# Weight dequantization in two alternating buffer sets, two chunks after each q tile of the attention

### Which function is being tuned?

```python
def dequant4bit(q, scale):
    return (q.astype(jnp.float32) - 7.5) * jnp.repeat(scale, BLOCK, axis=1)

x = x + _layernorm(attn(_layernorm(x)))      # D 2048, 16 heads of 128, softmax over 4096 keys
w_up = dequant4bit(w_up_q, w_up_scale).T     # w_up_q (8192, 2048)
y1 = x1 @ w_up + b_up + x1 @ w_up_lora_a @ w_up_lora_b
x2 = jax.nn.relu(y1)
w_down = dequant4bit(w_down_q, w_down_scale).T
y2 = x2 @ w_down + b_down + x2 @ w_down_lora_a @ w_down_lora_b
x = x + _layernorm(y2)
```

### Which lines change?

Every buffer of the dequantization exists twice, each set with semaphores of its own. A chunk waits for the store of the chunk two places earlier. Two chunks are emitted behind each q tile, where eight were emitted behind each head. The buffers are allocated at the start of the attention stage and freed at its end.

```diff
-    iqb5 = p5b.enter_context(nc.sbuf_tensor("iqb5", [128, C.D], I32))
...
+    iqb5 = [p5b.enter_context(nc.sbuf_tensor(f"iqb5_{i}", [128, C.D], I32)) for i in range(2)]
+    scb5 = [p5b.enter_context(nc.sbuf_tensor(f"scb5_{i}", [128, C.D // 64], F32)) for i in range(2)]
+    sbc5 = [p5b.enter_context(nc.sbuf_tensor(f"sbc5_{i}", [128, C.D], F32)) for i in range(2)]
+    dqb5 = [p5b.enter_context(nc.sbuf_tensor(f"dqb5_{i}", [128, C.D], BF16)) for i in range(2)]
...
-            if dq_state["last_store"]:
-                P.wait("g", fds[0], dq_state["last_store"])
-                P.wait("v", fds[0], dq_state["last_store"])
+            p = i % 2
+            if i - 2 in dq_state["store"]:
+                P.wait("g", fds[p], dq_state["store"][i - 2])
+                P.wait("v", fds[p], dq_state["store"][i - 2])
             if kind == "up":
-                P.dma("g", iqb5[:], wupq[rc * 128:(rc + 1) * 128, :], sem=fdl[0])
-                ds = P.dma("g", scb5[:], wups[rc * 128:(rc + 1) * 128, :], sem=fdl[0])
-                P.wait("v", fdl[0], ds)
+                P.dma("g", iqb5[p][:], wupq[rc * 128:(rc + 1) * 128, :], sem=fdl[p])
+                ds = P.dma("g", scb5[p][:], wups[rc * 128:(rc + 1) * 128, :], sem=fdl[p])
+                P.wait("v", fdl[p], ds)
...
             ctx_evac_done[qtglob] = P.ein("v", lambda e, cpar=cpar, h=h, qs=qs: e.tensor_tensor(
                 ctxT[h][:, qs], ps_c[cpar][:], linv_bc[cpar][:], ALU.mult), "vE")
             qtglob += 1
+            emit_dequant(2)
         P.inc("hD", 1)
         P.em("t", lambda e: e.nop().then_inc(P.sem["hD"], 1))
-        emit_dequant(8)
...
+    emit_dequant(len(dq_chunks))
     p3ps.close()
     p3.close()
+    p5b.close()
     P.barrier()
...
-    emit_dequant(len(dq_chunks))
-    p5b.close()
     P.barrier()
```

More of the change, by code:

```diff
@@ L283, in build_nc @@
         return nc, P, st
-    p5b = ExitStack()
-    iqb5 = p5b.enter_context(nc.sbuf_tensor("iqb5", [128, C.D], I32))
[L287 to L302, removed]
-            if dq_state["last_store"]:
-                P.wait("g", fds[0], dq_state["last_store"])
-                P.wait("v", fds[0], dq_state["last_store"])
-            if kind == "up":
-                P.dma("g", iqb5[:], wupq[rc * 128:(rc + 1) * 128, :], sem=fdl[0])
-                ds = P.dma("g", scb5[:], wups[rc * 128:(rc + 1) * 128, :], sem=fdl[0])
-                P.wait("v", fdl[0], ds)
[L310 to L334, removed]
@@ L537, in build_nc @@
             for h in range(C.NH)]
+    p5b = ExitStack()
+    iqb5 = [p5b.enter_context(nc.sbuf_tensor(f"iqb5_{i}", [128, C.D], I32)) for i in range(2)]
+    scb5 = [p5b.enter_context(nc.sbuf_tensor(f"scb5_{i}", [128, C.D // 64], F32)) for i in range(2)]
+    sbc5 = [p5b.enter_context(nc.sbuf_tensor(f"sbc5_{i}", [128, C.D], F32)) for i in range(2)]
+    dqb5 = [p5b.enter_context(nc.sbuf_tensor(f"dqb5_{i}", [128, C.D], BF16)) for i in range(2)]
+    P.mksem("vD")
+    fdl = P.fam("fdl", 2)
+    fds = P.fam("fds", 2)
@@ new lines, in build_nc, with emit_dequant, dqc, dqc2 @@
+    dq_chunks = [("up", rc) for rc in range(C.HC)] + [("dn", hc) for hc in range(C.HC)]
+    dq_state = {"i": 0, "store": {}, "deq": {}}
+    def emit_dequant(n):
+        for _ in range(n):
+            i = dq_state["i"]
+            if i >= len(dq_chunks):
+                return
+            dq_state["i"] = i + 1
+            kind, rc = dq_chunks[i]
+            p = i % 2
+            if i - 2 in dq_state["store"]:
+                P.wait("g", fds[p], dq_state["store"][i - 2])
+                P.wait("v", fds[p], dq_state["store"][i - 2])
+            if kind == "up":
+                P.dma("g", iqb5[p][:], wupq[rc * 128:(rc + 1) * 128, :], sem=fdl[p])
+                ds = P.dma("g", scb5[p][:], wups[rc * 128:(rc + 1) * 128, :], sem=fdl[p])
+                P.wait("v", fdl[p], ds)
+                def dqc(e, p=p):
+                    q3 = iqb5[p][:].rearrange("p (c d) -> p c d", d=64)
+                    o3 = dqb5[p][:].rearrange("p (c d) -> p c d", d=64)
+                    s3 = scb5[p][:].rearrange("p (c d) -> p c d", d=1).broadcast_to(
+                        [128, C.D // 64, 64])
+                    e.scalar_tensor_tensor(o3, q3, -7.5, s3, ALU.add, ALU.mult)
+                    return e.drain()
+                dq_state["deq"][i] = P.ein("v", dqc, "vD")
+                P.wait("y", "vD", dq_state["deq"][i])
+                dq_state["store"][i] = P.dma(
+                    "y", wup_deq_d[rc * 128:(rc + 1) * 128, :], dqb5[p][:], sem=fds[p])
+            else:
+                P.dma("g", iqb5[p][:], wdnq_t[rc * 128:(rc + 1) * 128, :], sem=fdl[p])
+                P.dma("g", sbc5[p][0:64, :],
+                      wdnsc_t[2 * rc:2 * rc + 1, :].broadcast_to([64, C.D]), sem=fdl[p])
+                ds = P.dma("g", sbc5[p][64:128, :],
+                           wdnsc_t[2 * rc + 1:2 * rc + 2, :].broadcast_to([64, C.D]), sem=fdl[p])
+                P.wait("v", fdl[p], ds)
+                def dqc2(e, p=p):
+                    e.scalar_tensor_tensor(dqb5[p][:], iqb5[p][:], -7.5, sbc5[p][:],
+                                           ALU.add, ALU.mult)
+                    return e.drain()
+                dq_state["deq"][i] = P.ein("v", dqc2, "vD")
+                P.wait("y", "vD", dq_state["deq"][i])
+                dq_state["store"][i] = P.dma(
+                    "y", wdn_deq_d[rc * 128:(rc + 1) * 128, :], dqb5[p][:], sem=fds[p])
```

### Where does the old version spend its time?

One profiled execution on the slowest core, in us unless ns is written; L12 is line 12 of the kernel. 1 busy time (PEld: TensorE's weight loads), 2 busy tenths in 40 slices (PEclk: granted clock), 3 DMA queues, 4 the chain that ended last, 5 costly groups with the idle time before them and its releaser, 6 DMA issues.

```text
span 7630.0 us, 60948 instructions; the slowest of 8 cores (7547.5 to 7630.0 us)
## 1 busy us (share of the span) xinstructions
PE 4966.2 (65%) x21121; PEld 1799.1 (24%) x21121; DVE 1711.6 (22%) x2419; ACT 1461.5 (19%) x1556; POOL 859.6 (11%) x1533
## 2 busy tenths in 40 slices
PE   0499696956666555455553440665999977987980
PEld 0144342411111111111110000222444433433430
DVE  6377111722222222111111111451000000000005
ACT  0011000124444333333332220000111110000000
POOL 0111111110111111101111100000111120011000
PEclk9999898978888777777776775887999998998995
DMA  7733535222233333444444445325222233233227
GB/s 235 142 73 68 107 74 95 71 38 88 88 102 103 103 107 101 122 105 107 112 114 103 117 114 134 117 110 111 70 68 68 67 83 111 82 104 122 81 84 263
DMA packets 672700, 794.60 MB, mean 104 GB/s; under 512 B 495824, under 2 KB 562384, under 8 KB 632832
## 3 DMA queue, kind: packets, MB, share of 16 engines
q0 software_dynamic: 122512, 480.19, 22.3%
q1 hardware_dynamic: 549888, 310.51, 16.0%
HBM read 497.39 MB, written 218.24 MB: 94 GB/s over the span
## 4 chain that ended last, share of the span: by engine, by line
PE 53%; DMA 24%; DVE 9%; another core or an unknown queue 4%; issue 3%; SPq 3%; POOL 3%; ACT 1%; DVEq 1%; POOLq 0%; ACTq 0%
PE pqk L425 15%; PE pu L811 12%; PE pd L901 12%; DMA sbc<-wdnsc_t 9%; DMA scb<-wups 4%; SPq L98 3%; PE ps_s L593 2%; PE ps_l L619 2%; DMA wdn_deq_d<-dqb 2%; DMA wup_deq_d<-dqb 2%; PE po L706 2%; DVE dqb L329 2%; DVE dqb L315 2%; PE ps_c L615 2%
## 5 line engine op out<-in xcount | busy, mean ns | idle before, releaser
L611 ACT ACTIVATE pbuf<-ps_s,bexp_all 128x1024 bf16<-128x1024 f32 x1024 | 1135.8, 1116 | 1805.4 <-PE ps_s L595 1804.9
L425 PE MATMUL pqk<-wfull,ltb 128*128 128x512 bf16 x5120 | 1112.5, 381 | 449.2 <-DMA bias_bc<-kb_r 302.5
L593 PE MATMUL ps_s<-qtb,ktb 128*128 128x512 bf16 x1024 | 409.4, 400 | 1326.5 <-DVE ctxT L638 1242.4
L901 PE MATMUL pd<-wd_sl,h2h 128*128 128x512 bf16 x4096 | 898.3, 383 | 65.2 <-DVE y2b L919 63.1
L811 PE MATMUL pu<-lt,wu_sl 128*128 128x512 bf16 x4096 | 928.4, 380 | 1.0 <-DVE xa_sb L784 1.0
L425 PEld LDWEIGHTS pqk<-wfull,ltb 128*128 128x128 bf16 x5120 | 502.4, 98 | 1058.8 <-issue 459.4
L901 PEld LDWEIGHTS pd<-wd_sl,h2h 128*128 128x128 bf16 x4096 | 403.2, 99 | 560.2 <-issue 86.2
L593 PEld LDWEIGHTS ps_s<-qtb,ktb 128*128 128x128 bf16 x1024 | 98.9, 97 | 1766.1 <-issue 1760.4
L811 PEld LDWEIGHTS pu<-lt,wu_sl 128*128 128x128 bf16 x4096 | 379.6, 98 | 482.3 <-issue 59.3
L706 PE MATMUL po<-wo_sb,ctxT 128*128 128x512 bf16 x1024 | 250.5, 410 | 322.8 <-DMA ob_bc<-ob_r 195.8
L615 PE MATMUL ps_c<-pbuf,vtb 128*128 128x512 bf16 x1024 | 392.7, 383 | 81.1 <-ACT pbuf L611 80.1
(11 more groups left out here) (113 smaller groups left out, 3109.8 us busy)
## 6 DMA issues: line engine op xcount, KB each, us to landing
iqb<-wupq POOLq DMA_DIRECT2D x64, 1024.0 KB, 5.0
iqb<-wdnq_t POOLq DMA_DIRECT2D x64, 1024.0 KB, 6.8
sbc<-wdnsc_t POOLq DMA_DIRECT2D x128, 512.0 KB, 9.7
wd_sl<-wdn_deq_d SPq DMA_DIRECT2D x512, 128.0 KB, 2.2
xb<-x_full SPq DMA_DIRECT2D x32, 1024.0 KB, 8.2
wup_deq_d<-dqb SPq DMA_DIRECT2D x64, 512.0 KB, 2.6
wdn_deq_d<-dqb SPq DMA_DIRECT2D x64, 512.0 KB, 2.6
h_d<-h2b POOLq DMA_DIRECT2D x256, 128.0 KB, 2.1
```

The costliest lines, as they stand in the source:

```text
L425: last = e.matmul(pp[:], ltb[lp][:, dc * 512 + t1 * 128: dc * 512 + (t1 + 1) * 128], wfull[:, dc * C.D + og * 512: dc * C.D + (og + 1) * 512],
L593: e.matmul(ps_s[sp][:, 0:512], ktb[hb][:, (2 * i) * 128:(2 * i + 1) * 128], qtb[hb][:, qs], start=True, stop=True)
L611: P.ein("s", lambda e, sp=sp, h=h: e.activation(pbuf[sp][:], ps_s[sp][:], AF.Exp, bias=bexp_all[:, h:h + 1], scale=1.0), "sE")
L901: last = e.matmul(pd[ti][:], h2h[:, hc * TH + ti * 128: hc * TH + (ti + 1) * 128], wd_sl[wp][:], start=first, stop=False)
```

### What were the times without the change?

| what | before |
|---|---|
| time, median of 2 runs (lowest to highest) | 8232.95 us (8216.46 to 8249.44) |
| the profiled execution's own time | 7632.1 us |
| its span (slowest core; all cores 7547.5 to 7630.0) | 7630.0 us |
| mean granted TensorE clock of that core | 0.848 |
| busy: PE, DVE, ACT, POOL | 65%, 22%, 19%, 11% |
| DMA queues, software and hardware, share of 16 engines | 22.3%, 16.0% |

### Faster or slower?

Run time went down by 14.0%.

| what | before | after |
|---|---|---|
| time, median | 7985.19 us (10 runs, 7649.45 to 8249.44) | 6777.44 us (13 runs, 6558.47 to 7143.89) |
| ratio | | 0.8595, 95% interval 0.8519 to 0.867 |
| the profiled execution's own time, span | 7632.1, 7630.0 us | 6770.89, 6769.3 us |
| core 3: span, mean granted TensorE clock | 7611.2 us, 0.850 | 6562.4 us, 0.902 |
| core 3: share of TensorE's busy time | 65% | 76% |

In some executions of either kernel the cores of one die, or of both, are granted a lower clock and end later; that spreads the times, the ratio is free of it, and the profiled execution of the changed kernel has it on cores 4 to 7, so its rows are read on core 3 here.

What follows compares the result with a forecast made beforehand. The prediction took VectorE's order of work to bound the attention stage: 32 x 27 + 32 x 35 + 84, about 2070 us instead of about 3100. With the gain near 1050 us taken over to the timed level, it forecast 7180 us, between 6950 and 7450.

Steps and rivals of the forecast that it cites:

- What bounds the stage: Attention stage: VectorE's order of work sets the end; TensorE gets two q tiles ahead, then stands still, 1242.4 us in 15 stalls.
- The cost before: Attention stage before the change: up head 168 us, down head some 220 us from 19 us chunks, stage about 3100 us.
- The up half after: Attention, up heads: VectorE's round about 22 us hides under a q tile of about 25 us; counted as 32 x 27.
- The down half after: Attention, down heads: loads of 20 to 24 us, limited by DMA engines, make rounds of 32 to 37 us; counted as 32 x 35.
- The sum: Attention stage after the change: 32 x 27 + 32 x 35 + 84, about 2070 us, a gain near 1050 us.
- The way to no gain: Attention: loads keep serial price, clock halves, 40 to 47 us a q tile, head loads late; about 8150 us; within 2%: 0.03.
- The level: Whole kernel: timed runs lie 600 us above the profiled one for reasons the trace doesn't show; gain taken over unchanged.

### Why was the prediction right about the kernel and wrong about the time?

The main cause of the measured outcome: before, eight dequantized chunks stood behind each head in VectorE's order, and in the same order in GpSimd's queue, which issues both their loads and the trip of the row sums through DRAM. With one round of row sums they took about 100 us in an up head and 144 us in a down head (core 3), and the trip added some 17 us, while TensorE could work ahead by only two q tiles (52 us). It stood still for 1238.2 us in 15 stalls on core 3. Two chunks behind each q tile, with their loads overlapped, fit under a 26 us tile in the up half and exceed it by 11 us in the down half, so 245.6 us of those stalls are left. The attention stage went from 3135 to 2085 us on core 3, and no other stage changed by more than 6 us. With the second buffer set alone (eight chunks still behind each head) the stage gained 510 us, with the new place alone (one buffer set) 719 us, with both 1050 us.

Point by point:

- What bounds the stage: right. The prediction said that the matmuls wait for VectorE's order of work. Both halves of the change, which leave the work and the matmuls alone, shortened exactly this wait, from 1238.2 us to 756.7 us with the second set alone and to 516.7 us with the place alone. VectorE's order and the order of GpSimd's queue moved together in every run, so which of the two holds the row sums back is not separated.
- The cost before: an up head of 168 us and a down head of some 220 us were forecast; 169.9 and 212.3 us is what the trace gives over the whole stage. The down head was too high because its chunk of 19 us was the first of a block; chunks follow each other every 17.3 us there on average.
- The up half after: a tile of 27 us was forecast, 26.0 us was measured. VectorE's round was forecast at about 22 us; one read in the trace takes 20.7 us and is hidden, with 5.2 us of waiting for TensorE behind it. The q tile of 25 us was read from 71.76 us said to hold two q tiles and the tail of the dequantization; what stands ahead of the two q tiles is the row sums' trip, 16.5 us from the reciprocal at 2357.84 us to the first matmul at 2374.32 us, which leaves some 27 us a tile.
- The down half after: a round of 35 us set by the loads was forecast, 36.8 us was measured. In one round that was read, 21.70 us are the loads and 12.6 us are row sums, issues and a dequantization. That the loads keep it above the pace of the matmuls is shown by the run without the scale loads, whose rounds took 26.2 us.
- The sum: a stage of about 2070 us and a gain near 1050 us were forecast; 2085 us and 1050 us were measured between the cuts of the stage, and core 3 as a whole went from 7611.2 to 6562.4 us, 1049 us less. The terms of the two halves missed by 1 us too much and 1.8 us too little a tile and partly cancel, so the sum is closer than its terms.
- The way to no gain: contention was to keep the loads at their serial price, and the denser stage was to be granted half the clock. The first came in part: VectorE's waits for loads fell from 532.0 to 81.3 us in the up half but only from 869.4 to 572.3 us in the down half, as the forecast of the down half had allowed for. The second did not come. The granted clock of the stage rose from 0.76 to 0.89, and in the up half from 0.82 (1640 to 3010 us) to 1.00 (1640 to 2490 us), the upper level of 2.4 GHz.
- The level: this is the step that failed. The prediction saw that the two timed runs (median 8232.95 us) lay 600 us above the profiled execution (7632.1 us), had no reason for it, and kept the whole 600 us in the forecast: 7180 us, between 6950 and 7450. The term was too large. The two early runs were the longest of ten; over the ten the kernel before had a median of 7985.19 us, which is 353 us above its profiled execution, and as little as 7649.45 us. The changed kernel's median of 6777.44 us is 215 us above its core 3 (6562.4 us).
- What the term is made of: a lower granted clock in executions that differ from each other. In an execution of the kernel before that took 8112.41 us, cores 4 to 7 had a mean clock of 0.78 and ended at 8044 to 8110 us, while cores 0 to 3 kept 0.85 and ended by 7632 us, as in the profiled one. In the profiled execution of the changed kernel core 5 was granted 0.81 instead of 0.93 ahead of attention and took 1875 us there instead of 1640 us; its attention took 2067 us, and core 3's 2085 us. There the surplus lay outside the stage that the change works on. Of the two early runs only the times are known, so that theirs has this cause is likely and not shown.
- The ratio: 7180 / 8232.95 is 0.872, and measured was 0.8595 (0.8519 to 0.867), so the forecast lies just outside the interval. The gain itself was right: 1050 us taken from the profiled 7632.1 us is a ratio of 0.862, inside the interval. A range that reached down to 7632.1 - 1050, or 6582 us, would have held the measured median.
- Left open: the two medians lie 1208 us apart, 159 us more than the gain of core 3, and the lowest times 1091 us apart (7649.45 and 6558.47 us). The 159 us are the difference between what the medians have above core 3, 374 us before (7985.19 - 7611.2) and 215 us after. Why a die is granted less in one execution than in another is not shown.

### What carries over to other kernels?

When side work is put into the queue of an engine that also frees a buffer for the main loop, compare the length of each block of it, with the way of the buffer's release behind it, with the main loop's lead (buffers times the period). Cut it until a block fits, and only then overlap what is left; here cutting was worth more than the second buffer set. Once it is overlapped, look at the bytes: here two rows of scales for each chunk, written to 64 partitions apiece, were half of what it loaded, and without them the down half kept the pace of the matmuls.

Before forecasting an absolute time, compare the timed median with the profiled execution. If they disagree and only two runs stand behind the median, the range has to reach from one level to the other.

### What the hardware did that was not expected

- A store slows down much when it meets a load. The 512 KB store took 2.65 us alone and 10.5 us beside a 2 MB load (medians from issue to landing 2.6 and 10.2 us), in the kernel with two sets and eight chunks behind a head. There the next load waited for it, so a chunk took 12.5 us on average, not the 11 us that the overlap was to bring, against 17.3 us serially.
- Pairs of loads gain little over single ones: 12.90 and 10.06 us one behind the other, 21.70 us together. Two chunks are 4 MB, so 21.70 us is about 190 GB/s (4 x 1.05 MB / 21.70 us). The Trainium skill (page "DMA: Bandwidth & Descriptors", the table at its head) puts the limit of HBM for one core at about 358 GB/s; this pair, and the 160 GB/s that the stage moved on average after the change, stay well below it. Which part of the path holds the rate down was not tried.
- After a stall TensorE starts again at half pace. The chain of waits of the kernel with two sets and eight chunks behind a head, core 5, begins here right behind a stall of TensorE:

```profile
2229.86 0.58 PE ps_s L595
2230.45 0.44 PE ps_s L597
...
2230.97 1.12 ACT pbuf L613
...
2232.23 0.58 PE ps_c L617
...
2234.06 0.32 PE ps_s L595
2234.38 0.21 PE ps_s L597
...
2235.55 0.32 PE ps_s L595
```

The same matmul of 512 columns (L597) takes 0.44 us right after the stall and 0.21 us some 4 us later, the lower and the upper clock level of 1.2 and 2.4 GHz. Where there are no stalls, in the up half after the change, the granted clock was 1.00, against 0.82 before. Each stall that goes thus gives back somewhat more than its own length. By an estimate from these rows it is about 1.4 us: the first six matmuls took 4.20 us (2234.06 - 2229.86), of which some 1.34 us went by for ScalarE between the second and the third, and the next six took 1.49 us (2235.55 - 2234.06).
